# Four experts in token halves and three over 512 tokens, instead of five and two

## The edit

`EARLY` goes from 5 to 4. Expert 4 then has one sum over 512 tokens in place of two over 256, and the chunks are numbered anew: 13 sums and 52 chunks. All four tables get new positions, in the attention part too. The entries below are those around the second half's input and at the end; the rest of the tables is of the same kind.

```diff
-EARLY = 5
+EARLY = 4
 SUMS = [(e, half * HALF, HALF) for half in range(2) for e in range(EARLY)] + [(e, 0, S) for e in range(EARLY, E - 1)] + \
     [(E - 1, half * HALF, HALF) for half in range(2)]
...
 TENSOR_MOVED, around the second half's input
-    ('L2', 6): 36.7233,
-    ('L1', 17): 36.7294,
     ('X2T', 1): 37.7218,
-    ('L2', 7): 37.9552,
-    ('L1', 18): 38.9785,
-    ('L2', 8): 40.0018,
-    ('GT', 1): 40.0463,
-    ('L2', 9): 40.0908,
-    ('L2', 10): 41.4077,
-    ('L1', 19): 42.6355,
+    ('L2', 9): 40.3756,
+    ('GT', 1): 40.727,
+    ('L1', 16): 41.0785,
+    ('L1', 17): 41.7691,
+    ('L2', 10): 41.9498,
+    ('L1', 18): 42.1304,
     ('L2', 11): 42.8531,
     ('L2', 12): 42.913,
-    ('L1', 20): 42.9288,
...
 TENSOR_MOVED, the end
-    ('L2', 47): 77.6954,
-    ('L1', 55): 77.8157,
+    ('L1', 51): 77.5485,
+    ('L2', 42): 77.575,
+    ('L2', 43): 77.6954,
+    ('L2', 44): 77.7555,
...
+    ('L2', 49): 85.5,
+    ('OA',): 86.0,
+    ('L2', 50): 86.5,
+    ('L2', 51): 87.5,
+    ('OT',): 87.6,
...
 SCALAR_MOVED
     ('HID', 12): 45.0953,
+    ('X2T', 1): 45.1539,
     ('HID', 13): 45.2125,
-    ('HID', 14): 46.9419,
-    ('HID', 16): 48.4375,
-    ('X2T', 1): 48.4421,
...
 VECTOR_MOVED
-    ('GT', 1): 50.1054,
     ('X2L', 1): 50.1233,
+    ('GT', 1): 50.2555,
...
```

More of the change, by code:

```diff
@@ L158 @@
     ('MX', 1, 0, 0): -0.846,
-    ('MX', 1, 1, 0): -0.844,
     ('NMT', 0): -0.842,
-    ('QS', 2, 0, 256): -0.6845,
+    ('QS', 2, 0, 256): -0.7501,
+    ('MX', 1, 1, 0): -0.6583,
     ('ST', 0, 0, 0): -0.6322,
[L163 to L167, removed]
+    ('MX', 1, 2, 0): 1.6962,
+    ('YT', 1): 1.6963,
     ('MX', 1, 3, 0): 1.7023,
+    ('ST', 0, 1, 0): 1.8079,
+    ('KS', 3, 0, 256): 1.819,
@@ L169 @@
+    ('MX', 2, 0, 0): 1.8745,
     ('KP', 1): 2.0521,
-    ('ST', 0, 3, 0): 2.474,
-    ('MX', 2, 0, 0): 2.7279,
-    ('NMT', 1): 3.5299,
+    ('ST', 0, 2, 0): 2.1715,
+    ('NMT', 1): 2.2908,
+    ('ST', 0, 3, 0): 2.5295,
+    ('VP', 0): 2.7282,
     ('QP', 1): 3.8312,
-    ('VP', 0): 4.4793,
-    ('MX', 2, 1, 0): 5.1273,
     ('ST', 1, 0, 0): 5.1278,
-    ('KS', 0, 256, 256): 5.128,
-    ('MX', 2, 2, 0): 5.1296,
+    ('MX', 2, 1, 0): 5.1279,
+    ('QS', 3, 0, 256): 5.1279,
+    ('MX', 2, 2, 0): 5.1288,
@@ L191 @@
     ('ST', 2, 0, 0): 8.2812,
-    ('ST', 2, 1, 0): 8.2916,
-    ('MX', 3, 2, 0): 8.3019,
     ('MX', 3, 3, 0): 8.427,
-    ('NT', 0): 9.3983,
-    ('ST', 2, 2, 0): 9.9272,
+    ('VP', 1): 8.788,
+    ('NT', 0): 8.9845,
+    ('MX', 3, 2, 0): 9.0264,
+    ('ST', 2, 1, 0): 9.0682,
     ('PV', 1, 0): 11.4273,
@@ L199 @@
     ('MX', 4, 0, 0): 11.5146,
-    ('ST', 2, 3, 0): 11.5198,
-    ('MX', 4, 0, 1): 11.7978,
-    ('NMT', 3): 12.0757,
+    ('ST', 2, 2, 0): 11.7604,
+    ('MX', 4, 0, 1): 12.0062,
+    ('NMT', 3): 12.2478,
+    ('MX', 4, 1, 0): 12.3167,
+    ('ST', 2, 3, 0): 12.3339,
     ('KS', 2, 256, 256): 12.3511,
-    ('MX', 4, 1, 0): 13.0233,
     ('MX', 4, 1, 1): 13.6954,
     ('ST', 3, 0, 0): 14.0517,
[L207 to L213, removed]
+    ('MX', 4, 2, 0): 14.4759,
+    ('QS', 1, 256, 256): 14.5021,
+    ('MX', 4, 2, 1): 14.5282,
+    ('ST', 3, 1, 0): 14.5284,
+    ('ST', 3, 2, 0): 14.5286,
+    ('MX', 4, 3, 0): 14.5288,
+    ('QS', 2, 256, 256): 14.529,
     ('MX', 4, 3, 1): 14.5296,
@@ L222 @@
     ('B1T',): 15.6524,
[L223 to L229, removed]
+    ('MX', 5, 1, 1): 15.886,
+    ('ST', 4, 0, 0): 16.1196,
+    ('MX', 5, 2, 0): 16.3815,
+    ('ST', 4, 0, 1): 16.4688,
+    ('KS', 3, 256, 256): 16.5877,
+    ('MX', 5, 2, 1): 16.7066,
     ('MX', 5, 3, 0): 16.8172,
-    ('ST', 4, 1, 1): 16.8512,
-    ('NT', 1): 16.8852,
+    ('ST', 4, 1, 0): 16.8512,
+    ('QS', 3, 256, 256): 18.1061,
+    ('ST', 4, 1, 1): 18.3096,
     ('MX', 5, 3, 1): 18.5131,
-    ('QS', 3, 256, 256): 18.5311,
-    ('ST', 4, 2, 0): 18.5491,
-    ('MX', 6, 0, 0): 18.554,
+    ('MX', 6, 0, 0): 18.5311,
+    ('NT', 1): 18.5371,
+    ('ST', 4, 2, 0): 18.5431,
+    ('MX', 6, 0, 1): 18.5491,
     ('ST', 4, 2, 1): 18.5552,
-    ('PV', 3, 0): 18.5558,
-    ('ST', 4, 3, 0): 18.5559,
+    ('PV', 3, 0): 18.5784,
+    ('PV', 3, 1): 18.5797,
     ('NMT', 5): 18.6116,
-    ('MX', 6, 0, 1): 18.6195,
+    ('ST', 4, 3, 0): 18.6195,
+    ('ST', 4, 3, 1): 18.6234,
     ('MX', 6, 1, 0): 18.6274,
-    ('ST', 4, 3, 1): 18.6288,
-    ('PV', 3, 1): 18.6302,
     ('MX', 6, 1, 1): 19.4385,
[L246 to L256, removed]
+    ('NT', 2): 21.1782,
+    ('ST', 5, 0, 0): 21.1883,
+    ('MX', 6, 2, 0): 21.1983,
+    ('ST', 5, 0, 1): 21.2184,
+    ('MX', 6, 2, 1): 21.5585,
+    ('ST', 5, 1, 0): 21.7755,
+    ('NT', 3): 21.9318,
+    ('MX', 6, 3, 0): 21.9712,
+    ('MX', 6, 3, 1): 22.0106,
+    ('ST', 5, 1, 1): 22.2473,
+    ('MX', 7, 0, 0): 22.3153,
     ('ST', 5, 2, 0): 22.3664,
@@ L260 @@
     ('PV', 4, 2): 22.5828,
[L261 to L267, removed]
-    ('ST', 5, 3, 1): 23.8051,
[L269 to L272, removed]
+    ('ST', 5, 2, 1): 22.908,
+    ('NMT', 6): 22.9126,
+    ('MX', 7, 0, 1): 22.915,
+    ('ST', 5, 3, 0): 22.9162,
+    ('MX', 7, 1, 0): 22.9173,
+    ('MX', 7, 1, 1): 23.7152,
+    ('PV', 4, 3): 23.7601,
+    ('ST', 5, 3, 1): 23.8051,
+    ('AT', 0): 24.0478,
+    ('MX', 7, 2, 0): 24.1073,
+    ('ST', 6, 0, 0): 24.1667,
+    ('NT', 4): 24.5641,
+    ('MX', 7, 2, 1): 24.6439,
     ('ST', 6, 0, 1): 24.7236,
-    ('MX', 7, 3, 0): 24.9524,
-    ('WO', 0): 26.1848,
-    ('MX', 7, 3, 1): 26.229,
+    ('WO', 0): 25.8571,
+    ('MX', 7, 3, 0): 26.0651,
     ('ST', 6, 1, 0): 26.2732,
-    ('ST', 6, 1, 1): 26.45,
-    ('PV', 5, 0): 26.5361,
-    ('NT', 4): 26.5468,
+    ('ST', 6, 1, 1): 26.3174,
+    ('PV', 5, 0): 26.3616,
+    ('MX', 7, 3, 1): 26.5131,
     ('ST', 6, 2, 0): 26.5574,
-    ('ST', 6, 2, 1): 26.5663,
-    ('PV', 5, 1): 26.8235,
+    ('PV', 5, 1): 26.5596,
+    ('ST', 6, 2, 1): 26.8852,
     ('ST', 6, 3, 0): 26.9469,
-    ('NMT', 7): 27.7972,
+    ('NMT', 7): 27.4727,
     ('X2T', 0): 27.9984,
+    ('ST', 6, 3, 1): 28.0242,
     ('PV', 5, 2): 28.05,
     ('PV', 5, 3): 28.2,
-    ('ST', 6, 3, 1): 28.5276,
     ('ST', 7, 0, 0): 28.9578,
-    ('GT', 0): 29.0421,
-    ('L1', 0): 29.1264,
-    ('ST', 7, 0, 1): 29.7755,
+    ('GT', 0): 29.4547,
+    ('L1', 0): 29.4776,
+    ('ST', 7, 0, 1): 29.5005,
     ('L1', 1): 29.7912,
     ('ST', 7, 1, 0): 29.8068,
[L296 to L299, removed]
+    ('L1', 2): 29.8224,
+    ('ST', 7, 1, 1): 30.0225,
+    ('NT', 5): 30.0264,
+    ('L1', 3): 30.2183,
     ('ST', 7, 2, 0): 30.4102,
@@ L317 @@
     ('L1', 8): 32.1864,
[L318 to L321, removed]
+    ('NT', 7): 32.2789,
+    ('L1', 9): 32.3714,
+    ('L1', 10): 32.6757,
+    ('L1', 11): 32.7353,
+    ('L1', 12): 32.7801,
+    ('AT', 1): 32.7875,
     ('L2', 0): 32.795,
     ('L2', 1): 32.9146,
-    ('AT', 1): 33.0341,
-    ('L1', 12): 34.8224,
-    ('L2', 2): 35.1198,
     ('WO', 1): 35.4172,
-    ('L1', 13): 35.4211,
-    ('L2', 3): 35.425,
-    ('L2', 4): 35.4375,
@@ L331 @@
[L331 to L334, removed]
+    ('L1', 13): 35.4209,
+    ('L2', 2): 35.4245,
+    ('L2', 3): 35.4278,
+    ('L1', 14): 35.6529,
+    ('L2', 4): 36.0837,
+    ('L2', 5): 36.2992,
     ('L2', 6): 36.7233,
-    ('L1', 17): 36.7294,
+    ('L1', 15): 36.9729,
+    ('L2', 7): 37.2225,
+    ('L2', 8): 37.4721,
     ('X2T', 1): 37.7218,
-    ('L2', 7): 37.9552,
-    ('L1', 18): 38.9785,
-    ('L2', 8): 40.0018,
-    ('GT', 1): 40.0463,
@@ L416 @@
-    ('L1', 54): 77.6352,
-    ('L2', 47): 77.6954,
-    ('L1', 55): 77.8157,
-    ('OT', 1): 88.5}
-SCALAR_MOVED = {('QS', 0, 0, 256): -0.951,
-    ('KZ', 0, 0): -0.9492,
+    ('L2', 13): 43.9349,
+    ('L2', 14): 44.438,
+    ('L1', 19): 46.2941,
+    ('L1', 20): 47.5131,
+    ('L2', 15): 48.0594,
+    ('MKT', 1): 48.6056,
+    ('L1', 21): 50.2365,
+    ('L1', 22): 50.416,
+    ('L1', 23): 50.7434,
+    ('L1', 24): 51.1423,
+    ('L2', 16): 52.4265,
+    ('L1', 25): 52.5141,
+    ('L2', 17): 52.7467,
@@ new lines @@
+    ('L1', 26): 52.9792,
+    ('L2', 18): 53.0722,
+    ('L1', 27): 53.5417,
+    ('L1', 28): 53.9188,
+    ('L1', 29): 54.0445,
+    ('L2', 19): 55.615,
+    ('L1', 30): 57.1855,
+    ('L1', 31): 58.557,
+    ('L2', 20): 58.5924,
+    ('L2', 21): 58.6278,
+    ('L2', 22): 58.6717,
+    ('L1', 32): 58.6739,
+    ('L2', 23): 58.6761,
+    ('L1', 33): 58.6805,
+    ('L1', 34): 59.8234,
+    ('L2', 24): 60.808,
+    ('L2', 25): 61.9094,
+    ('L1', 35): 63.0109,
+    ('L2', 26): 63.3293,
+    ('L2', 27): 63.4718,
@@ new lines @@
+    ('L1', 36): 63.6142,
+    ('L2', 28): 63.902,
+    ('L1', 37): 64.1899,
+    ('L1', 38): 64.4778,
+    ('L2', 29): 64.7656,
+    ('L2', 30): 65.1427,
+    ('L2', 31): 65.1881,
+    ('L2', 32): 65.2039,
+    ('L1', 39): 65.2197,
+    ('L1', 40): 65.2355,
+    ('L1', 41): 66.3774,
+    ('L2', 33): 70.6978,
+    ('L1', 42): 70.8399,
+    ('L2', 34): 70.982,
+    ('L1', 43): 71.2662,
+    ('L1', 44): 71.2669,
+    ('L2', 35): 71.7125,
+    ('L1', 45): 71.8798,
+    ('L2', 36): 71.9634,
+    ('L1', 46): 72.0471,
@@ new lines @@
+    ('L1', 47): 72.4688,
+    ('L2', 37): 72.7692,
```

(405 more changed lines are left out.)

191 lines of the change are left out of this document (24 added, 167 removed).

## The computation

```python
# LN = layer norm; B=8, S=512, D=128, 16 heads of 8; 8 experts, hidden H=512, top 2
x = x + attn(LN(x))          # attn: LN with weights, causal softmax, wo, and its own residual
x = x + moe(LN(x))
def moe(x):
    gate = x @ W_gate                                    # [S, 8]
    kth = top_k(gate, 2)[..., -1:]
    mask = softmax(where(gate >= kth, gate, -inf))       # two weights per token, else 0
    h = relu(einsum('bsd,edh->bseh', x, W1) + b1)        # every expert on every token
    y = einsum('bseh,ehd->bsed', h, W2) + b2
    return (y * mask[..., None]).mean(axis=-2)
```

## Baseline

| | |
|---|---|
| time, median of 3 | 119.25 us (119.2 to 119.3) |
| the profiled execution: its own time, span of its slowest core | 119.14 us, 117.4 us |
| spans of the eight cores | 115.9 to 117.4 us |
| TensorE matmul busy | 107.6 us (92%) |
| TensorE weight load busy | 92.3 us (79%) |
| VectorE busy | 94.8 us (81%) |
| GpSimd busy | 88.4 us (75%) |
| ScalarE busy | 77.9 us (66%) |

### Its profile

How to read it: one execution, slowest core, us unless ns; L and a number is a source line. 1 busy time by engine, 2 the same in 40 slices (tenths; PEclk the granted TensorE clock), 3 DMA queues, 4 the chain that set the end, 5 groups by cost and what they waited for, 6 DMA issues and landing times.

```text
span 117.4 us, 2764 instructions; the slowest of 8 cores (115.9 to 117.4 us)
## 1 busy us (share of the span) xinstructions
PE 107.6 (92%) x844; PEld 92.3 (79%) x844; DVE 94.8 (81%) x300; ACT 77.9 (66%) x186; POOL 88.4 (75%) x115
## 2 busy tenths in 40 slices
PE   4978798999999999999999998988999999699990
PEld 4966697977878886877966997987999979598880
DVE  5687847679799899895899659998989994997781
ACT  2314546988799986798875785866998789751200
POOL 7399933997699772956888685976999879999500
PEclk9999959999999999999999999999999999999999
DMA  2693010011453453230422192000074000000003
GB/s 67 126 247 105 0 47 1 17 44 46 86 177 95 129 184 98 88 90 0 146 59 69 29 262 75 0 0 0 8 173 190 0 0 0 0 6 0 0 0 89
DMA packets 9037, 8.07 MB, mean 69 GB/s; under 512 B 1288, under 2 KB 7488, under 8 KB 9024
## 3 DMA queue, kind: packets, MB, share of 16 engines
q1 hardware_dynamic: 8448, 7.65, 23.8%
q10 hardware_dynamic: 576, 0.26, 0.8%
HBM read 6.84 MB, written 0.28 MB: 61 GB/s over the span
## 4 chain that ended last, share of the span: by engine, by line
PE 76%; DVE 12%; POOL 4%; issue 4%; ACT 1%; DVEq 0%; POOLq 0%
PE st_ps L1643 10%; PE shared L1617 10%; PE pv_ps L1660 9%; PE st_ps L1566 7%; PE shared L1711 5%; PE shared L1713 4%; PE shared L1712 4%; DVE o_sb L1532 2%; PE st_ps L1729 2%; PE shared L1555 2%; PE shared L1583 2%; PE shared L1598 2%; PE st_ps L1730 2%; PE shared L1601 2%; PE st_ps L1732 2%
## 5 line engine op out<-in xcount | busy, mean ns | idle before, releaser
L1414 DVE CUSTOM_DVE_ANT_0 junk<-shared,mask 128x384 f32<-128x384 f32 (+2 forms) x64 | 28.1, 487 | 5.0 <-PE shared L1617 4.0
L1284 ACT ACTIVATE p<-st_ps 128x384 f32<-128x384 f32 (+1 forms) x48 | 24.0, 528 | 4.7 <-PE st_ps L1643 4.1
L1209 POOL TENSOR_TENSOR w_lo<-w_raw,w_hi 128x512 fp32r<-128x512 f32 x16 | 20.9, 1306 | 4.4 <-DVE w_hi L1422 4.4
L1617 PE MATMUL shared<-kz,q 128*128 128x512 f32 (+3 forms) x49 | 18.5, 414 | 1.2 <-ACT kz L1255 0.9
L1203 POOL TENSOR_SCALAR_AFFINE_SELECT p<-p 128x256 f32<-128x256 f32 x32 | 12.7, 415 | 7.6 <-ACT p L1284 7.3
L1643 PE MATMUL st_ps<-q,kz 128*128 128x256 f32 x96 | 17.6, 282 | 0.1
L1643 PEld LDWEIGHTS st_ps<-q,kz 128*128 128x128 f32 x96 | 14.8, 189 | 3.4 <-ACT p L1284 1.9
L1101 POOL TENSOR_TENSOR kz<-p,kz 128x256 fp32r<-128x256 f32 (+1 forms) x15 | 14.1, 951 | 3.8 <-DVE p L1507 3.0
L1711 PE MATMUL shared<-x,w_lo 128*128 128x256 f32 (+1 forms) x44 | 13.9, 316 | 1.1 <-DVE p L1507 0.6
L1325 ACT ACTIVATE kz<-shared,b_t 128x256 fp32r<-128x256 f32 (+1 forms) x17 | 8.6, 503 | 8.3 <-PE shared L1713 8.2
L1101 POOL TENSOR_TENSOR kz<-early,kz 128x256 fp32r<-128x256 f32 x15 | 11.7, 798 | 2.4 <-DVE early L1507 2.1
(11 more groups left out here) (149 smaller groups left out, 303.8 us busy)
## 6 DMA issues: line engine op xcount, KB each, us to landing
...
```

The source lines that it names most:

```text
L1209: g.tensor_tensor(w_lo[:, n, part], w_raw[:, step[1] % WRAW, :], w_hi[:, n, part].bitcast(F32), ALU.subtract).then_inc(w_lo_ready, 1)
L1284: a.activation(p[:, s % 2, h, 4 * u:4 * u + w // P, :].rearrange("p b q -> p (b q)"), st_ps[:, n % 2, 0:w], ACT.Exp, scale=scale).then_inc ...
L1414: last = v.tensor_tensor_reduce(out=junk[:, n % 2, part], in0=bank_of(step)[:, part], in1=mask[:, S - w:S], op0=ALU.add, op1=ALU.min, scal ...
L1617: last = t.matmul(bank_of(step)[:, at:at + len(heads) * w].rearrange("p (h k) -> p h k", k=w), q1[:, g, i * P:(i + 1) * P], kz[:, g, heads ...
```

## Measured

Run time went down by 1.0%.

Over 20 runs of each, the kernel before takes 119.3 us (median) and the changed one 118.52 us; the ratio of their times is 0.990, with a 95% interval of 0.9873 to 0.9926. The ratio leaves out executions counted as slow, 8 of the 20 of the changed kernel, each with one core at a granted clock of 0.982 to 0.986, while the medians are over all runs and give 0.9935. So the gain is 0.6 to 1.0%, depending on which runs are counted. The forecast was 118.7 us between 117.6 and 120.0.

The account below looks back on a forecast made before the run. The prediction took TensorE, almost without pause from about 60 to 110 us, to bound the expert part. It summed 119.25 - 1.3 + 0.6 + 0.1 = 118.65 us and predicted 118.7 us, between 117.6 and 120.0 us.

Parts of the forecast that it names:

- TensorE's own work stays the same: Expert 4 on TensorE: one 512-token pass takes 0.23 us, a 256-token pass 0.11 us, so merging leaves its work unchanged.
- The waits of TensorE for VectorE: Expert part: the 1.01 us sum-bank wait goes and half the 0.56 us hidden-bank wait goes, -1.3 us.
- The first second-half chunk has less work ahead of it: Start of second half: 26 chunk passes ahead instead of 33; 2.3 us less cover, mostly recovered by the new order, +0.6 us.
- The feared loss of cover: Strongest way to slower: second half's input comes no earlier, the full 2.3 us of cover becomes a pause, 120.25 us.
- The transposes that begin the second half of the output: End: they wait for the next to last sum, while the last first-layer chunk comes earlier; about even, +0.1 us.
- The new places in attention: Attention part: the new positions of its steps were taken as nothing.
- The three terms of the expert part: Expert part: shorter TensorE waits -1.3 us, less cover for the second half's input +0.6 us, the end +0.1 us.

## Review

### Why the prediction came out near, and which of its steps were wrong

**The main cause** of the shorter time is the order of the steps in the expert part, not the running of expert 4 over 512 tokens. With expert 4 merged and the old order kept, the kernel took 1.0092 of the time before. With the change's order of the expert part and the old order of attention it took 0.9877: expert 4 is merged and attention is as before in both, so the order of the expert part makes the difference. With five experts in halves and three steps moved earlier on VectorE (the combine that frees a sum bank, the low part of the second half's input, one hidden chunk) it took 0.9882, and the combine alone, put ahead of the next chunk's writes, gave 0.9937. The change as a whole took 0.990.

"The stretch" below is the time from the second half's transpose to the end of the last output matmul, 41.97 us before and 41.07 after in the median of the cores.

1. *TensorE's own work stays the same.* Held: a pass of 512 tokens takes 0.23 us and one of 256 takes 0.11 to 0.12 in both traces.
2. *The waits of TensorE for VectorE, 1.01 us for a sum bank and 0.56 for a hidden bank, shrink by 1.3 us.* They shrank by more: the first is gone, the second is at most 0.23 us on any core. The reason given was wrong in part. The prediction put both to a loaded VectorE, which merging would relieve; but shortly before the first wait VectorE stood idle for 1.51 us, with the freeing combine behind a chunk that had not arrived. Merging without the new order did shrink the first, to at most 0.16 us, but left a wait of 1.30 us for a hidden bank.
3. *The first second-half chunk has less work ahead of it, +0.6 us.* Mis-sized: it came out even. The pause of 0.53 us went, and one of 0.49 us stands ahead of the gate's matmuls. The mechanism is right: VectorE makes the low part of the input ahead of the gate's copies, at 72.53 us, 1.14 us after the transpose begins, against 3.66 us before. The feared loss of cover did show where the order was kept: the transpose then waited 1.22 us instead of 0.56.
4. *The transposes that begin the second half of the output stand ahead of the last two chunks, while the last first-layer chunk comes earlier: about even, +0.1 us.* This is the step that failed. TensorE's pauses at the end went from 0.22 and 0.15 us to 0.80 and 0.23 (core 1), +0.66 us. The place of the transposes alone costs 1.28 us: with them put back behind the last chunk, the stretch is 39.79 us instead of 41.07, and no pause of 0.15 us or more is left at the end. What the earlier first-layer chunk gave is not measured by itself.
5. *The new places in attention count as nothing.* No reason was given, and this failed too, by less. By themselves they took 1.0032 of the time before (1.0000 to 1.0064), and cores at full clock took 117.0 us instead of 116.2; in the change such cores took 115.3 us, and 114.75 with the old places of attention and weight splits (0.9877 of the time before).

So 118.65 us was near the measured 118.52 by luck, because errors cancelled. The three terms of the expert part were to give -1.3 + 0.6 + 0.1 = -0.6 us. On core 1 the pauses gave -1.57, -0.04 and +0.66, -0.95 in all, and the stretch fell by 0.79 us there and by 0.90 in the median of the cores. The waits and the input thus gave more than forecast; the end took most of that back, and the attention part more.

**What stays open:** whether merging helps once the order suits it. Five experts with the three moves took 0.9882 and four experts with the change's expert order and the old attention order 0.9877, which these intervals cannot tell apart, and no run had all of that order with five experts. Nor is it shown how much each of the new places gives by itself.
